# Order of block 1's preparation and the splitting of the experts' weights in a one-core language-model tower

### What is the reference?

```python
h = where(text, tok_emb[x], codebook[x - 8000] @ proj_w.T)      # [2, 1024, 512]

n = layernorm(h)                                                # attention part
gx, ga = sigmoid(n @ W_in.T) split in two halves of 512
log_a  = -8 * ga * softplus(a_param)                            # tiled over 4 heads
b      = sqrt(1 - exp(2 log_a)) * gx * n
h      = h + scan(s_t = exp(log_a_t) * s_{t-1} + b_t)           # along the sequence

n = layernorm(h)                                                # experts: E = 8, F = 64, top 2
w = the two largest of softmax(n @ G), others 0
h = h + sum_e w_e * down_e(silu(gate_e n) * up_e n) + sum_e w_e * lora_B_e(lora_A_e n)
```

### What does the change do?

In the start-up VectorE takes the embedding, first norm and low halves of block 1 ahead of most of the low parts of the experts' weights: the low part of piece 1 moves behind block 1's first two norms, pieces 2 and 3 behind its low halves, piece 4 to behind `clamp(0, 1)`. On ScalarE the high part of piece 6 moves from ahead of `gate_tanh(0, 3)` to behind block 1's last high half, and the gates' tanh come one place earlier between the pieces.

```diff
@@ ScalarE
             gate_tanh(0, 0)
             high_ffn(1)
+            gate_tanh(0, 1)
             high_ffn(2)
-            gate_tanh(0, 1)
             high_ffn(3)
+            gate_tanh(0, 2)
             high_ffn(4)
-            gate_tanh(0, 2)
             high_ffn(5)
-            high_ffn(6)
             gate_tanh(0, 3)
             decays(0, 0)
             gate_tanh(0, 4)
@@
             gate_tanh(0, 6)
             high_1(1, 2)
             high_1(1, 3)
+            high_ffn(6)
             decays(0, 2)
             gate_tanh(0, 7)
             decays(0, 3)
@@ VectorE
             low_ffn(0)
             embed(1, 0)
-            low_ffn(1)
             embed(1, 2)
             gate_x(0, 0)
-            low_ffn(2)
             norm_1(1, 0)
             norm_1(1, 1)
+            low_ffn(1)
             gate_x(0, 1)
-            low_ffn(3)
-            clamp(0, 0)
             norm_1(1, 2)
             low_1(1, 0)
             norm_1(1, 3)
             low_1(1, 1)
-            low_ffn(4)
+            clamp(0, 0)
+            low_ffn(2)
+            low_1(1, 2)
+            low_1(1, 3)
+            low_ffn(3)
             gate_x(0, 2)
             clamp(0, 1)
-            low_1(1, 2)
-            low_1(1, 3)
+            low_ffn(4)
             gate_x(0, 3)
             clamp(0, 2)
             clamp(0, 3)
```

### Where does the old version spend its time?

The page is one execution under the profiler, slowest core; times in us unless marked ns, Lnnn a source line. Parts: engine busy times, 40 slices in busy tenths (PEclk is TensorE's granted clock), DMA queues, the critical chain, the costliest instruction groups (busy, mean ns, idle before and its releaser), DMA issues.

```text
span 344.6 us, 4309 instructions
## 1 busy us (share of the span) xinstructions
PE 309.6 (90%) x1446; PEld 244.2 (71%) x1446; DVE 229.9 (67%) x422; ACT 129.7 (38%) x201; POOL 124.9 (36%) x107
## 2 busy tenths in 40 slices
PE   0577976979799999999799999998899999999996
PEld 0356754858578778888578778886777777877784
DVE  5576889896978996306978995368445997364231
ACT  5133953851471731222572631214365421112210
POOL 6788869857600354002600352008000451001220
PEclk9999898999999999999999999999999999999999
DMA  3275520022000001100000001100000001100002
GB/s 111 82 265 176 201 62 1 7 77 79 0 3 0 0 2 61 61 0 0 0 0 0 0 0 61 63 1 0 0 3 0 0 2 61 61 3 0 0 30 91
DMA packets 6591, 13.47 MB, mean 39 GB/s; under 512 B 1738, under 2 KB 2073, under 8 KB 6576
## 3 DMA queue, kind: packets, MB, share of 16 engines
q1 hardware_dynamic: 4352, 10.05, 8.1%
q0 software_dynamic: 1792, 2.91, 3.1%
q10 hardware_dynamic: 432, 0.33, 0.3%
HBM read 10.90 MB, written 4.19 MB: 44 GB/s over the span
## 4 chain that ended last, share of the span: by engine, by line
PE 65%; DVE 16%; issue 7%; POOL 5%; DMA 1%; ACT 0%; DVEq 0%; POOLq 0%
PE ring L281 14%; PE ring L283 13%; PE ring L282 13%; PE rows L281 5%; PE rows L283 5%; PE rows L282 5%; DVE chan L837 3%; DVE normed L796 3%; PE turn L312 2%; PE ring L404 2%; POOL hidden L1173 2%; POOL rstd L1203 2%; DVE chan L854 1%; PE turn L343 1%; DVE ffn_lo L959 1%
## 5 line engine op out<-in xcount | busy, mean ns | idle before, releaser
L1226 POOL TENSOR_TENSOR xg_lo<-prod,xg_hi 128x512 fp32r<-128x512 f32 x20 | 33.8, 1696 | 85.8 <-ACT xg_hi L652 85.8
L281 PE MATMUL ring<-x_hi,ffn_hi 128*128 128x512 f32 x144 | 58.5, 406 | 0.0
L283 PE MATMUL ring<-x_hi,ffn_lo 128*128 128x512 f32 x144 | 56.3, 391 | 0.0
L282 PE MATMUL ring<-x_lo,ffn_hi 128*128 128x512 f32 x144 | 56.2, 391 | 0.0
L281 PE MATMUL ring<-xg_hi,win_hi 128*128 128x512 f32 (+1 forms) x108 | 41.0, 380 | 0.0
L1200 POOL TENSOR_SCALAR rstd<-moments 128x4 f32<-128x4 f32 (+1 forms) x9 | 2.4, 264 | 104.7 <-DVE moments L773 104.6
L283 PE MATMUL ring<-xg_hi,win_lo 128*128 128x512 f32 (+1 forms) x108 | 39.6, 367 | 0.0
L282 PE MATMUL ring<-xg_lo,win_hi 128*128 128x512 f32 (+1 forms) x108 | 39.6, 366 | 0.0
L281 PEld LDWEIGHTS ring<-x_hi,ffn_hi 128*128 128x128 f32 x144 | 27.0, 188 | 8.2 <-issue 2.9
L796 DVE TENSOR_SCALAR normed<-hidden,moments,rstd 128x512 f32<-128x512 f32 (+1 forms) x32 | 26.2, 839 | 9.0 <-POOL rstd L1203 8.7
L281 PE MATMUL rows<-ffn_hi,xg_hi 128*128 128x512 f32 x80 | 32.2, 403 | 0.0
(11 more groups left out here) (147 smaller groups left out, 624.5 us busy)
## 6 DMA issues: line engine op xcount, KB each, us to landing
out<-hidden SPq DMA_DIRECT2D x16, 256.0 KB, 2.0
hidden<-w_ffn SPq DMA_DIRECT2D x4, 512.0 KB, 5.8
decay<-w_in SPq DMA_DIRECT2D x2, 512.0 KB, 4.7
mix<-w_in SPq DMA_DIRECT2D x2, 512.0 KB, 6.8
prod<-w_ffn SPq DMA_DIRECT2D x2, 512.0 KB, 3.6
chan<-w_ffn SPq DMA_DIRECT2D x1, 512.0 KB, 3.7
chan<-proj ACTq DMA_DIRECT2D x1, 256.0 KB, 4.8
latents<-codebook,image_idx POOLq DMA_INDIRECT x16, 2.6
```

Source lines behind the costliest of these rows:

```text
L281: pe.matmul(acc, w_hi, x_hi, start=first, stop=False)
L282: pe.matmul(acc, w_hi, x_lo, start=False, stop=False)
L283: return pe.matmul(acc, w_lo, x_hi, start=False, stop=last)
L1226: pool.tensor_tensor(xg_lo[:, c, :], prod[:, c % 3, :], xg_hi[:, c, :].bitcast(F32), ALU.subtract)\
```

### What were the times without the change?

| what | before |
| --- | --- |
| time, median of 3 runs | 346.4 us (345.46 to 346.56) |
| span of the profiled execution, first to last instruction | 344.6 us |
| mean granted TensorE clock | 0.990 of full |
| busy: TensorE matmul | 309.6 us (90%) |
| busy: VectorE | 229.9 us (67%) |
| busy: ScalarE | 129.7 us (38%) |
| busy: GpSimd | 124.9 us (36%) |

### What happened to the run time?

About level: a run takes 0.43% more time than it did.

The change made the kernel slower: 347.0 us median (346.68 to 348.73) against 345.64 us (344.87 to 347.2), 16 runs each, ratio 1.0043 with a 95% interval of 1.0027 to 1.0059, or about 1.5 us. Forecast were 349.6 us from 346.4, 3.2 us more, with a range from 347.0 to 351.8.

What follows compares the result with a forecast made beforehand. VectorE and GpSimd's and ScalarE's orders bound the start-up, TensorE all after 97 us. GpSimd's 4 to 6 us delay less 1.15 slack, less freer gathers, gave +3.2 us: 349.6 us, range 347.0 to 351.8.

Steps and rivals of the forecast that it cites:

- Piece 6 comes later, and with it GpSimd's queue: Start-up: piece 1's later split frees piece 6's buffer late, so GpSimd's own split ends at 61 to 63 us, 4 to 6 later.
- What of that reaches the end: At block 0's second reciprocal deviation: 4 to 6 us less 1.15 slack, less something for freer gathers, gives +3.2 us.
- The first two norms start no sooner: Block 1's start-up: with two pieces put behind, its first two norms gain nothing and VectorE idles there some 2 us.
- The scan ends 0 to 2 us later: Block 0's last scan: about 1 to 2 us regained ahead of it, yet it ends 0 to 2 us later.
- TensorE waiting for VectorE throughout: Before 97 us: TensorE waits, 2.42 us for block 0's last scan and again for block 1's norm.
- The way to the other side: Start-up: low halves 2 to 3 us sooner, gathers absorb the delay, VectorE loses 2 us stalls: 345.0 us; faster 0.07.

### Why was the prediction right in its direction and too high in its size?

The main cause of the 1.5 us: with the change GpSimd stands idle 6.17 us for the high part of weight piece 6, whose transfer must wait until VectorE has split piece 1 out of the same buffer. Its queue then reaches block 0's second reciprocal deviation at 86.94 instead of 84.90 us, and TensorE's experts start 2.04 us later. Behind it lies a second, shorter delay, which takes over where the first is removed: TensorE waits 5.15 us at the loop for VectorE's last weight split and leaves that wait at the lower clock, 1.2 GHz (granted clock 0.63 on average between 64 and 68 us). Four times and their ratios to the kernel before show it: the change took 347.0 us (1.0043); with GpSimd's split of piece 6 put behind block 3's gathers, so that GpSimd does not wait, 348.02 us (1.0047); with TensorE's clock held up alone, by 40 transposes in the idle time, 347.6 us (1.0044); with both 345.58 us (0.9986), VectorE's and ScalarE's new order left in place. GpSimd's delay is enough by itself: with TensorE at work, statistics were ready at 82.71 us and GpSimd only at 85.40, and moving GpSimd's split in that kernel, nothing else, brought the 2 us back.

**Piece 6 comes later, and with it GpSimd's queue: right, with the size in the range.** Forecast was an end of GpSimd's split 4 to 6 us later, by the buffer and by ScalarE's order; it was 4.56 (61.54 instead of 56.98 us). By the trace either of the two reasons would have done: the transfer landed at 57.8 us, and ScalarE came free for it at 58.05.

**What of that reaches the end: mis-sized, and this is the step that failed.** The forecast took off 1.15 us of slack and some 0.65 for gathers that run freer, from a middle of 5, and came to 3.2. Measured from the end of piece 6's split to the end of the latents' split, GpSimd's queue took 86.96 - 61.54 = 25.42 us instead of 83.74 - 56.98 = 26.76. So 1.34 came back there, twice what was allowed for, mostly in block 3's four latent gathers (5.84 instead of 7.52 us). 4.56 - 1.34 - 1.15 = 2.07, which is the 2.04 of the trace. The rest of the gap between 2.07 and 3.2 is the delay at 4.56 instead of 5. The medians moved by somewhat less than the two profiled spans, 1.5 against 1.9 us. That 347.0 us is just the lower end of the forecast range is chance: the forecast counted from 346.4 us, the median of three executions, and over 16 the kernel before takes 345.64 us.

**"The first two norms start no sooner": wrong.** Block 1's first two norms started 1.19 us sooner, 47.84 instead of 49.03 us. The forecast held the reciprocal deviation to be a fixed length and took VectorE's split beside it for a free filler. It was not: GpSimd's power operation took 1.87 us beside VectorE's subtraction and 1.04 beside an idle VectorE, and with one split (piece 2's) put back there it took 1.87 again. It did not move the time clear of the noise, however: with that split back the kernel took 347.91 us (ratio 1.0045), as GpSimd's gathers behind took up most of the difference.

**"The scan ends 0 to 2 us later": wrong in sign, and without weight.** It ended 0.40 us sooner, 77.03 instead of 77.43 us. Neither that nor block 1's earlier low halves was worth anything here, because GpSimd and TensorE came later than VectorE.

**TensorE was left out.** The forecast had TensorE waiting for VectorE throughout, so nothing could come from it. But it passes into the loop only when all five of VectorE's weight splits are there, and the last of them moved from 61.63 to 64.99 us. Where GpSimd's wait was removed, this took its place: block 1's first four gates took 13.5 us instead of 11.2 and the turn of the scan kept VectorE waiting 2.32 us. In the changed kernel's own profile, where the clock came back sooner, it would have cost some 0.4 us by itself (statistics ready at 85.08 instead of 84.69). How much it would cost there in the median with GpSimd out of the way stays open: moving GpSimd's split also delayed VectorE's last one by 1.1 us.

**The way to the other side** that the forecast named, GpSimd's gathers swallowing the delay and VectorE losing its stalls, happened in part: 1.34 us of 4.56 came back, and GpSimd's clearing of a buffer no longer met the clamps.

### What carries over to other kernels?

When work is moved behind something on one engine, follow every semaphore that it raises, not only the obvious consumer: here one split fed a transfer, through it two more engines, and the fifth of the same count opened a loop for TensorE. When taking a delay away brings nothing, the delay is not yet cleared. Look at which engine waits in that run, since a second path may have taken over, or the edit itself may have lengthened it, and take both away together before a theory is dropped. Idle time that is moved on TensorE can cost something beyond the wait itself, because the work behind it ran at a lower clock: block 1's first four gates took 12.7 to 13.5 us here instead of 11.2.

### What did the runs show of the hardware that was not expected?

TensorE's clock after an idle wait. After 5.15 us idle the granted clock was 0.63 between 64 and 68 us (0.55 with GpSimd's split later, after 4.46 us), matmuls of 128x256 took 0.41 instead of 0.28 us, and eight transposes after 5.08 or 5.74 us idle took 1.97 instead of 1.03 to 1.09 us. With 40 transposes of 0.11 us in the gap the stretch ran at 1.00.

The start-up's clock. In the profiles with spans of 344.6 (before), 346.5, 346.6, 346.7 and 346.7 us the granted clock between 34 and 46 us was 0.86 or 0.87; in those with 343.7, 345.0 and 345.3 us it was 1.00 (in the first and last of these it was 0.88 between 20 and 34 us instead). What the low stretch costs, and that its place matters, is not shown: no kernel here has a profile of each kind.

A small GpSimd operation is not safe from VectorE: the power of 128x4 elements took 1.87 us beside a VectorE subtraction of two 128x1024 inputs, 1.04 us beside an idle VectorE.
